# A selective-scan block between two expert layers: the X projection between two dt replicates, the shared expert of the x chain in slot 31, taps over three slots, one GpSimd product a slot sooner

### What does this kernel compute?

```python
x = x + 0.5 * ffn(layernorm(x))      # first expert layer: the kernel's "x" chain
x = x + attn(layernorm(x))           # selective scan:     the kernel's "y" work and its scans
x = x + 0.5 * ffn(layernorm(x))      # second expert layer: the kernel's "w" chain

def ffn(x):                          # 8 experts, top 2 by gate, and one shared expert
    hidden = square(relu(einsum('nd,ehd->neh', x, w1)))
    moe    = einsum('ned,ne->nd', einsum('neh,edh->ned', hidden, w2), we)
    return moe + square(relu(x @ cfc.T)) @ cproj.T

def attn(x):                         # 256 channels, 16 states
    xb, z = split(rmsnorm(x) @ in_proj_w.T)
    xc    = silu(conv_b + sum_k shifted(xb, k) * conv_w[:, k])     # 4 taps
    dt_low, B, C = split(xc @ x_proj_w.T)                          # the X projection
    dt    = softplus(dt_low @ dt_proj_w.T + dt_proj_b)
    h_t   = exp(dt_t * A) * h_(t-1) + dt_t * xc_t * B_t            # along 512 steps
    y     = (sum over states of h_t * C_t) + xc * D
    return rmsnorm((y * silu(z)) @ out_proj_w.T + x_in)
```

### Which lines change?

The X projection moves on TensorE from the end of slot 20 to slot 21, behind that slot's `dtu` replicate, and the `dt` replicate of slot 20 moves behind it; a second `dt` replicate then ends slot 21. ScalarE's copy of the projection moves from slot 20 to slot 19. The shared expert of the x chain, so far the last of nine in slot 8, becomes the first, in slot 31 of the iteration before; the chain's last matmul, its transposes back and its residual addition each come one slot sooner. The second half's taps are divided over slots 15 and 16, and the two z matmuls go from slot 16 to 17. The products for `B` and `C` go from slots 27 and 30 to 26 and 28, and some softplus steps move by a slot. GpSimd's small product `nb["x"]` is made in slot 4 and not in slot 5. The work itself is the same.

```diff
-        X_FIN, X_STACK = 10, 2
-        X_E = (0, 1, 2, 3, 4, 5, 6, 7, 8)
-        X_D = (1, 2, 3, 4, 5, 6, 7, 8, 9)
+        X_T, X_FIN, X_STACK = 9, 9, 2
+        X_U = (NT - 1, 0, 1, 2, 3, 4, 5, 6, 7)
+        X_D = (0, 1, 2, 3, 4, 5, 6, 7, 8)
...
-        Y_TAP = ((14, 14, 14, 14), (15, 15, 15, 15))
-        Y_Z, Y_SILU, Y_XP = (16, 16), 18, 20
-        Y_DT, Y_EX, Y_LG, Y_TM, Y_HI = (21, 24), (21, 25), (22, 26), (23, 28), (24, 29)
+        Y_TAP = ((14, 14, 14, 14), (15, 15, 16, 16))
+        Y_Z, Y_SILU, Y_XP = (17, 17), 18, 21
+        Y_DT, Y_EX, Y_LG, Y_TM, Y_HI = (21, 24), (21, 25), (22, 27), (23, 28), (24, 29)
...
-        Y_B, Y_C = 27, 30
+        Y_B, Y_C = 26, 28
...
-        G_LN, G_NORM, G_T, G_GATE, G_BIAS = 3, 5, 7, 8, 9
+        G_LN, G_NB, G_NORM, G_T, G_GATE, G_BIAS = 3, 4, 5, 7, 8, 9
...
# TensorE
+            def ordered_up(m, j, p):
+                if j == 0:
+                    pe.wait_ge(xnT_ok["x"], m + 1)
+                    pe.wait_ge(C_ok, m)
+                elif j == 1:
+                    pe.wait_ge(relu_ok["x"], m + 1)
+                else:
+                    pe.wait_ge(t_ok["x"], m * E + j - 1)
+                pe.matmul(bank["x"][:], w1T[:, first_order[j], :], xnT["x"][p][:], start=True, stop=True).then_inc(full["x"], 1)
+
+            def ordered_down(m, j):
+                pe.wait_ge(hid_ok["x"], m * (E + 1) + j + 1)
+                last = pe.matmul(pAcc[:], w2T[:, first_order[j], :], hid[j % 2][:], start=(j == 0), stop=(j == E))
+                last.then_inc(hid_used["x"], 1)
...
-                    if k == Y_XP:
-                        project((silu_ok, m + 1), [xpT[:, h, :] for h in range(HV)], [u_[1 - p][h] for h in range(HV)])
...
-                    if k + A_AHEAD < NT:
+                    if k == Y_XP and "x" in parts:
+                        project((silu_ok, n + 2), [xpT[:, h, :] for h in range(HV)], [u_[1 - p][h] for h in range(HV)])
+                    if k == Y_XP:
+                        replicate_dt(n, k + A_AHEAD - 1)
+                    elif k == Y_XP - 1:
+                        pass
+                    elif k + A_AHEAD < NT:
                         replicate_dt(n, k + A_AHEAD)
...
                     side_slot(k, n, p, parts)
+                    if k == Y_XP:
+                        replicate_dt(n, k + A_AHEAD)
+                    if k == X_U[0] and n < NB - 2:
+                        ordered_up(n + 2, 0, p)
...
# ScalarE
+            def ordered_hidden(m, j):
+                if j == 0:
+                    act.wait_ge(full["x"], use_x(m, UX_MM) + 1)
+                    act.activation(tS[0][:], bank["x"][:], ACT.Relu).then_inc(relu_ok["x"], 1)
+                    act.wait_ge(relu_ok["x"], m + 1)
+                else:
+                    act.wait_ge(t_ok["x"], m * E + j)
+                if j >= 2:
+                    act.wait_ge(hid_used["x"], m * (E + 1) + j - 1)
+                act.activation(hid[j % 2][:], tS[j % 2][:], ACT.Square).then_inc(hid_ok["x"], 1)
...
-                    if k == Y_XP:
+                    if k == Y_XP - 2:
                         act.wait_ge(full["x"], use_x(m, UY_DTL) + 1)
                         act.activation(dbl[:], bank["x"][0:XR, :], ACT.Copy).then_inc(dbl_ok, 1)
...
                     side_slot(k, n, p, parts)
+                    if k == X_U[0] and n < NB - 2:
+                        ordered_hidden(n + 2, 0)
...
# GpSimd
-                if "g" in parts and k == G_NORM:
+                if "g" in parts and k == G_NB:
                     pool.wait_ge(rstd_ok["x"], n + 3)
                     pool.tensor_tensor(nb["x"][:], mean_["x"][:], rstd["x"][:], ALU.mult).then_inc(nb_ok["x"], 1)
```

More of the change, by code:

```diff
@@ L462, in side_slot @@
                 if "x" in parts:
[L463 to L473, removed]
+                    for j in range(1, E + 1):
+                        if k == X_U[j]:
+                            ordered_up(m, j, 1 - p)
+                    for j in range(E + 1):
+                        if k == X_D[j]:
+                            ordered_down(m, j)
+                    if k == X_T:
                         pe.wait_ge(oT_ok["x"], m + 1)
-                        untranspose("x", (relu_ok["x"], m + 1), oT)
+                        untranspose("x", (t_ok["x"], m * E + E), oT)
                 if "w" in parts:
@@ L672, in prologue @@
                 pe.wait_ge(zc_ok, HV)
+                ordered_up(1, 0, 1)
             schedule(iteration, prologue, epilogue)
@@ L753, in side_slot @@
                 if "x" in parts:
-                    for e in range(E + 1):
-                        if k == X_E[e]:
-                            square("x", m, e, use_x(m, UX_MM + e))
+                    for j in range(1, E + 1):
+                        if k == X_U[j]:
+                            ordered_hidden(m, j)
                     if k == X_D[E]:
@@ L959, in prologue @@
                 first_hi(1)
+                ordered_hidden(1, 0)
             act.preload_act_table_set("natural_log_exp_and_others")
@@ L1093, in expert_relu, with ordered_relu @@
                 dve.scalar_tensor_tensor(tS[e % 2][:], bank[c][:], 0.0, wbc[:, e, :], ALU.max, ALU.mult).then_inc(t_ok[c], 1)
+            def ordered_relu(m, j):
+                e = j - 1
+                if e % 2 == 0:
+                    dve.wait_ge(w_bcast["x"][e // 2], m * 16 + 16)
+                dve.wait_ge(full["x"], use_x(m, UX_MM + j) + 1)
+                if j >= 2:
+                    dve.wait_ge(hid_ok["x"], m * (E + 1) + j - 1)
+                dve.scalar_tensor_tensor(tS[j % 2][:], bank["x"][:], 0.0, wbc[:, e, :], ALU.max, ALU.mult).then_inc(t_ok["x"], 1)
             def y_skip(n, h, p):
@@ L1118, in side_slot @@
                 if "x" in parts:
-                    for e in range(E):
-                        if k == X_E[e]:
-                            expert_relu("x", m, e, use_x(m, UX_MM + e))
+                    for j in range(1, E + 1):
+                        if k == X_U[j]:
+                            ordered_relu(m, j)
                     if k == X_FIN:
@@ L1345, in prologue @@
             def prologue():
-                side_slot(G_NORM, -2, 0, ("g",))
-                side_slot(G_NORM, -1, 1, ("g",))
+                side_slot(G_NB, -2, 0, ("g",))
+                side_slot(G_NB, -1, 1, ("g",))
                 for k in (Y_LN, Y_NORM, Y_RES):
```

### What does the profiler show before the change?

One profiled execution on the slowest core, in us unless ns is written; L12 is line 12 of the kernel. 1 busy time (PEld: TensorE's weight loads), 2 busy tenths in 40 slices (PEclk: granted clock), 3 DMA queues, 4 the chain that ended last, 5 costly groups with the idle time before them and its releaser, 6 DMA issues. The chain is left out here.

```text
span 901.4 us, 8646 instructions
## 1 busy us (share of the span) xinstructions
PE 725.8 (81%) x2360; PEld 321.9 (36%) x2360; DVE 678.4 (75%) x1264; ACT 501.5 (56%) x954; POOL 436.1 (48%) x410
## 2 busy tenths in 40 slices
PE   1863877797889887988799887988799779867866
PEld 1321333243334442344334342444334333422432
DVE  1433786888969886998679896889599967999642
ACT  1337455646666557756575656756676557534322
POOL 0010345754647454754566454845466555756300
PEclk9976888789889998998899998999899889968968
DMA  4304201220035003420333004500233021202002
GB/s 145 107 1 121 77 1 59 66 76 0 22 131 153 2 0 112 135 60 0 100 96 110 0 1 130 154 23 0 96 116 83 0 95 40 66 0 95 12 1 105
DMA packets 32977, 58.41 MB, mean 65 GB/s; under 512 B 6080, under 2 KB 15520, under 8 KB 32928
## 3 DMA queue, kind: packets, MB, share of 16 engines
q1 hardware_dynamic: 31776, 56.15, 21.0%
q10 hardware_dynamic: 1152, 1.70, 0.6%
HBM read 38.70 MB, written 2.36 MB: 46 GB/s over the span
## 5 line engine op out<-in xcount | busy, mean ns | idle before, releaser
L1286 POOL TENSOR_TENSOR pS<-hS,Crep 128x512 f32<-128x512 f32 x256 | 327.4, 1280 | 314.3 <-DVE hS L990 313.7
L990 DVE TENSOR_TENSOR_SCAN hS<-aS,pU 128x512 f32<-128x512 f32 x256 | 309.7, 1210 | 0.0
L982 DVE TENSOR_TENSOR pU<-pU,Brep 128x512 f32<-128x512 f32 x256 | 176.4, 689 | 57.7 <-PE pU L448 56.6
L690 ACT ACTIVATE aS<-pA,a_neg 128x512 f32<-128x512 f32 x256 | 174.1, 680 | 63.8 <-PE pA L439 62.5
L448 PE MATMUL pU<-stk,rep_sel 128*128 128x512 f32 x256 | 166.4, 650 | 53.4 <-DVE hS L990 38.4
L439 PE MATMUL pA<-stk,rep_sel 128*128 128x512 f32 x256 | 116.4, 455 | 57.2 <-ACT aS L690 56.1
L733 ACT ACTIVATE hid<-tS 128x512 f32<-128x512 f32 x126 | 79.3, 630 | 112.0 <-DVE tS L1093 106.7
L418 PE MATMUL pAcc<-hid,w2T 128*128 128x512 f32 x252 | 133.2, 611 | 0.5 <-ACT hid L733 0.5
L448 PEld LDWEIGHTS pU<-stk,rep_sel 128*128 128x128 f32 x256 | 52.5, 205 | 152.9 <-DVE hS L990 89.3
L439 PEld LDWEIGHTS pA<-stk,rep_sel 128*128 128x128 f32 x256 | 53.5, 209 | 102.0 <-ACT aS L690 83.4
L456 PE MATMUL pY<-pS,sum_sel 128*32 128x512 f32 x512 | 78.7, 691 | 0.7 <-POOL pS L1286 0.7
(11 more groups left out here) (227 smaller groups left out, 907.4 us busy)
## 6 DMA issues: line engine op xcount, KB each, us to landing
wbc<-w_dram SPq DMA_DIRECT2D x64, 512.0 KB, 4.8
stk<-lo SPq DMA_DIRECT2D x64, 128.0 KB, 2.4
stk<-hi_dt SPq DMA_DIRECT2D x32, 128.0 KB, 2.6
stk<-hi_du SPq DMA_DIRECT2D x32, 128.0 KB, 2.3
x_in<-in_x SPq DMA_DIRECT2D x8, 256.0 KB, 6.6
out<-x SPq DMA_DIRECT2D x7, 256.0 KB, 2.3
w1T<-in_w1T ACTq DMA_DIRECT2D x2, 256.0 KB, 4.6
w2T<-in_w2T ACTq DMA_DIRECT2D x2, 256.0 KB, 13.4
```

The costliest lines, as they stand in the source:

```text
L690: act.activation(aS[k % 4][:], pA[:], ACT.Exp, scale=a_neg[:, k:k + 1]).then_inc(dA_ok, 1)
L982: dve.tensor_tensor(pU[g % 3][:], pU[g % 3][:], Brep[p][:], ALU.mult).then_inc(b_ok, 1)
L990: dve.tensor_tensor_scan(hS[k % 4][:], aS[k % 4][:], pU[g % 3][:], 0.0, ALU.mult, ALU.add).then_inc(h_ok, 1)
L1286: pool.tensor_tensor(pS[k % 8][:], hS[k % 4][:], Crep[p][:], ALU.mult).then_inc(p_ok, 1)
```

### How long did it take before?

| | before |
|---|---|
| time, median of 3 runs | 903.5 us (903.05 to 903.8) |
| profiled execution, its own time | 903.16 us |
| its span in the profile | 901.4 us |
| mean granted TensorE clock | 0.888 of full |
| TensorE (PE) busy | 725.8 us, 81% |
| VectorE (DVE) busy | 678.4 us, 75% |
| ScalarE (ACT) busy | 501.5 us, 56% |
| GpSimd (POOL) busy | 436.1 us, 48% |

### What happened to the run time?

New time over old: 0.9915, so faster.

The changed kernel took 897.0 us (median of 5, 893.67 to 897.8), the kernel before 903.78 us beside it: a ratio of 0.9915, with a 95% interval of 0.9889 to 0.9941. That is 6.8 us less, where about 25 us were forecast.

What follows compares the result with a forecast made beforehand. VectorE, with 32 scans a batch, was taken to stand still only for TensorE, and TensorE, in order, for ScalarE. The sum was 903.5 - 17 - 10 + 2 = 878.5, stated as 879 us, range 867 to 894.

Steps and rivals of the forecast that it cites:

- 17 us for the X projection: TensorE, X projection and dtu replicate ahead of the dt replicate: start about 2.6 us sooner, later chain 2.4 us, 7 batches.
- 10 us for the GpSimd product: GpSimd's product one slot earlier: waits for neither norm nor addition, 2.0 us in each of 5 batches.
- 2 us lost at the start: Start of the run: 2 us added to the forecast time.
- the zero: Shared expert moved from chain's end to before the first expert: about 1 us back, 1 us lost, TensorE's work equal.
- the residual addition's old wait of 1.42 us: End of the shared expert's chain: VectorE waits 1.42 us; about 1 us taken back there.
- the 94 us: Middle of the run: a batch takes about 94 us.
- The rival that is left: Steady batches, from the experiments: TensorE's granted clock paces them at 99.0 us, small gains handed back; no chance given.

### Why was the prediction wrong?

**The main cause.** The prediction counted 17 us for the X projection, 10 us for the GpSimd product, 2 us lost at the start, and nothing for the shared expert, whose move it took to win about 1 us at one end of its chain and lose 1 us at the other. That step, the zero, failed. The x chain's transposes back and its residual addition, moved from slot 10 to slot 9, cost nearly all of what was missing: with only these two put back to slot 10, and the shared expert still first in slot 31, the kernel took 880.0 us instead of 897.0 (ratios to the kernel before of 0.9753, interval 0.9729 to 0.9778, and 0.9915, interval 0.9889 to 0.9941). That is 17 us by the times, 15 us by the ratios, and 14.3 us in the batches of the two profiled executions. With the whole move of the shared expert undone it took 879.2 us.

**What happens in slot 9.** The prediction read the residual addition's old wait of 1.42 us as slack that a shorter chain would give back. But the addition moved with the chain. In slot 9 the transposes stand behind a state sum on TensorE, and VectorE has one scan fewer to do before it needs them. These are the lines of the changed kernel's timeline at that place (L395 the gate, L463 and L454 the two replicates, L471 the state sum, L389 the transposes, L1167 the residual addition; the last column is the idle time before and what ended it):

```profile
307.66 1.06 PE L395 MATMUL bank_w<-gateT,xnT_x 128*128 128x8 f32 x8 [0.85 <-ACT xnT_x L724]
308.57 0.49 PE L463 MATMUL pU<-stk,rep_sel 128*128 128x512 f32 x1
308.89 0.60 PE L454 MATMUL pA<-stk,rep_sel 128*128 128x512 f32 x1
309.42 1.94 PE L471 MATMUL pY<-pS,sum_sel 128*32 128x512 f32 x8
311.29 1.12 PE L389 MATMUL bank_x<-ident,oT 128*128 128x128 f32 x4
```

The state sum takes 1.94 us and the transposes 1.12 us, against 1.06 and 0.60 us in the kernel with the chain's end back in slot 10. The addition then waits 2.46 us, and in that other kernel it does not wait. VectorE's waits at this one line, by the views of the line in the two kernels (us in all, times), first changed, then with the end put back:

```profile
  PE bank_x L389: 12.9, 7
```

```profile
  PE bank_x L389: 1.2, 1
```

**The clock has a part in it.** When the shared expert's move was made alone on the kernel before, the same instructions stood in the same order in slot 9 and the addition waited 0.92 us: the state sum ran there in 1.06 us. In the changed kernel TensorE's granted clock falls to its lower level, 1.2 GHz, in just this stretch of every steady batch. The windows view shows it (length; busy us and instructions of PE, PEld, DVE, ACT, POOL; granted clock; DMA), for slots 8 and 9 of two batches of the changed kernel, and then for slots 8 to 10 of the kernel with the end put back:

```profile
406.00:412.00 6.00, 5.23 (x24) 2.54 (x24) 3.53 (x5) 3.91 (x9) 2.71 (x3) 0.72 0.00 0
505.00:511.00 6.00, 5.23 (x24) 2.52 (x24) 3.53 (x5) 3.92 (x9) 2.71 (x3) 0.72 0.00 1
```

```profile
399.00:405.00 6.00, 4.82 (x30) 2.89 (x30) 5.97 (x11) 5.14 (x12) 3.75 (x4) 1.00 0.00 0
494.70:500.70 6.00, 4.82 (x30) 2.89 (x30) 5.97 (x12) 5.12 (x12) 3.88 (x4) 1.00 0.01 1
```

VectorE is busy for 3.53 of 6 us in the one and 5.97 of 6 us in the other. In slot 10, too, the addition waits 0.92 us in kernels whose clock is full from the start of the batch to this point: the one with only the GpSimd product moved and the one with only the projection moved. It waits 1.42 us in the kernel before, whose clock falls ahead of slot 8. So by the waits, 0.9 us of the 2.46 stands at full clock in either slot, and the other 1.5 us is the clock. The gain that the prediction counted on comes only where the shorter chain still ends in slot 10. Why the clock falls in the one kernel and not in the other stays open: their programs are the same from the start of the batch to this point, and TensorE's last wait before it is 0.85 us in both. The Trainium skill, "TensorE: Matmul & The Clock Gate", Part 1, says that activity releases a throttle, that the clock is then 2.4 in place of 1.2 GHz, and that the hardware's monitor is free-running, so that one and the same kernel can meet it at different points. The two rates roughly fit the state sums of 1.06 and 1.94 us here; no run here shows the monitor.

**The shared expert's other end.** In slots 1 and 2 the changed kernel loses 1.6 us a batch against the kernel before, where the prediction said about 1 us. Against the kernel with the whole move undone, the one with only the chain's end in slot 10 loses 2.1 us there and wins 2.1 us back up to slot 23, so that the expert's place and the shorter chain cancel (880.0 against 879.2 us). So the zero in the sum held for the expert, with both its halves about twice the size that was said, and not for the slot that moved with it.

**The projection.** The prediction said that the projection could start when SiLU ends, and that 7 batches would win 2.4 us each, 17 us. With this part alone the kernel took 882.1 us instead of 902.5: 20.4 us. The mechanism was right: the projection's start in the changed kernel moved from 2.6 us behind SiLU's end to 0.06 us behind it (340.47 + 1.91, then 342.44), because it no longer stands behind a `dt` replicate whose exponential waits for a table load. But its own place gave 2.1 us a batch, 15 us in all, and not 2.4. Most of the rest came in slots whose program did not change: VectorE's wait for an expert's matmul ahead of slot 8 fell from 2.18 to 1.18 us, at a granted clock of 1.00 in place of 0.50. The prediction named no such gain. The table load takes 1.28 us in the timelines; the Trainium skill, "ScalarE: Activation LUTs", section "What ACT_TABLE_LOAD costs", gives about 1283 ns, and the trace agrees for the load itself.

**The GpSimd product.** The prediction said 2.0 us in 5 batches, 10 us. Alone it took the kernel from 902.5 to 894.6 us, 7.9 us. Both waits, 1.92 us on ScalarE and 2.18 us on VectorE, are gone; in some batches up to 1.8 us of the gain is lost again behind them. About 1 us of the 2.18 was the half clock, as the 1.18 us with the projection moved alone shows.

**The sum.** Both of these parts together, without the rest of the change, took 877.0 us: 25.8 us less than before, where the prediction's 17 and 10 make 27. That the sum came so close is in part luck: one of the two measured 20.4 us alone, the other 7.9 us, and they overlap. The term that was set to zero was worth 15 to 17 us, more than half of them. The 2 us for the start is not settled: the changed kernel's first scan comes 0.9 us later than in the kernel before, but with the chain's end put back, and the same prologue, it comes 3.1 us sooner. And a batch in the middle takes 99.0 us, not the 94 us from which the prediction set out; no term of the sum rests on that.

**The rival that is left.** The batches in the middle take 99.0 us before and after, as if something fixed paced them. That they keep 99.0 us whatever is changed is refuted: with the parts one by one they took 95.6 to 101.4 us, and with the chain's end put back 95.6. A weaker form is not. Two quite different programs, the kernel with only the projection moved and the changed kernel with only the chain's end put back, both settle at 95.55 to 95.58 us, and the kernel before and the changed one both at 98.93 to 99.01 us. With the product and the projection together the granted clock falls every 95.57 us, while the batches grow from 94.8 to 95.4 us towards that. So it may be that the falls of the clock hold the batch to one of a few lengths, and that a small wait tips it from one to the next. No experiment here tests this. What is shown is that the slot of the chain's end decides between the two lengths in the changed kernel; that the gains and losses listed slot by slot would each have their price alone is not.

### What carries over to other kernels?

When a chain is made one step shorter, ask separately whether its end should move with it: a fixed slot is a place in every engine's program, and what stands ahead of the end in the new slot, and how much work is left to fill the wait, can cost more than the step saved. A wait at the end of a chain is slack only if the instruction that waits stays where it is. Where a change has several parts, compare the start of the same instruction in both traces slot by slot: a lead that grows and shrinks within each batch shows a gain that a total hides. And before a wait is counted as a gain, look at the granted clock of the matmul that ends it: here 1.0 us of a wait of 2.18 us went away in a kernel that left this place of the program as it was.

### What was not expected of the hardware?

One and the same sequence of matmuls (gate, two replicates, state sum), with a wait of 0.82 to 0.85 us ahead of it, ran at full granted clock in two kernels; in a third the granted clock of that stretch was 0.72 on average, in each of four batches in a row. The place of a stretch at half clock is thus not read from the code around it; it has to be read from the trace of the kernel as it is, and a change of order elsewhere in the batch can move it onto the path, as here, or off it, as with the projection moved alone.
